# Order of the last expert tile's work, of the first late block's combines and of row transposes in a fused expert kernel

### Which function is being tuned?

```python
xf = cond(x, itok, weights).reshape(-1, c)              # einsum('bct,bcd->bdt', x, w[subject])
top_p, top_i = jax.lax.top_k(softmax(xf @ gate_w.T), 2)
combine = zeros((n, 8)).at[arange(n)[:, None], top_i].set(top_p)
h = silu(einsum('nc,efc->enf', xf, expert_fc1)) * einsum('nc,efc->enf', xf, expert_fc2)
y = einsum('ne,enc->nc', combine, einsum('enf,ecf->enc', h, expert_proj))
shared = silu(xf @ shared_fc1.T) * (xf @ shared_fc2.T) @ shared_proj.T
y = y + sigmoid(xf @ shared_gate_w.T) * shared
return x + y
```

### What does the change do?

There are three parts. In the last expert tile, ScalarE's gates and VectorE's products stand one or two places earlier among the forms of the first late block. In that block, the combines with numbers 2 to 5 stand after rows 3 to 6 of the first eight rows, number 6 stands ahead of the fourth chunk, and none stands ahead of the fifth and sixth. The slots of the row transposes after the second row begin one or two later, and the transposes of a single tile's hidden values come one slice later where `turned_late` isn't empty.

```diff
-            def turning(order, starts=(0, 4, 11, 15, 22)):
+            def turning(order, starts=(0, 4, 12, 17, 23)):
...
                     up_slice(i + 1, 0, 0, k)
-                    if k == 0:
+                    if k == (1 if turned_late(i) else 0):
                         single_transpose(i)
...
             act.wait_ge(ex.o_full, ROW0[XT - 1])
-            late_x_hi(0, P1)
-            late_x_hi(0, P6)
-            for j, p in enumerate((P7, P5, P2)):
-                expert_gate(XT - 1, j)
+            for at, p in enumerate((P1, P6, P7)):
                 late_x_hi(0, p)
-            late_x_hi(0, P4)
-            late_x_hi(0, P3)
+                expert_gate(XT - 1, at)
+            for p in (P5, P2, P4, P3):
+                late_x_hi(0, p)
...
             late_x_lo(0, P1)
+            expert_hidden(XT - 1, 0)
             late_x_lo(0, P6)
+            expert_hidden(XT - 1, 1)
             late_sum(0, 3)
-            for j, p in enumerate((P7, P5, P2)):
-                expert_hidden(XT - 1, j)
+            expert_hidden(XT - 1, 2)
+            for p in (P7, P5, P2, P4, P3):
                 late_x_lo(0, p)
-            late_x_lo(0, P4)
-            late_x_lo(0, P3)
...
                 for r in range(HROWS):
                     if r:
                         late_row(b, 0, r)
-                    if r % 2 == 0:
-                        ahead = 2 if b else 0
-                        at_least(dve, late.o_kept, b * TEAMS * HROWS + min(r, ahead + r // 2) + 1)
-                        late_pick(HROWS * b + ahead + r // 2)
+                    if r in ((2, 4, 6) if b else (0, 2, 3, 4, 5, 6)) or (b and r == 0):
+                        t = 2 + r // 2 if b else max(r - 1, 0)
+                        at_least(dve, late.o_kept, b * TEAMS * HROWS + min(r, t) + 1)
+                        late_pick(HROWS * b + t)
                 for j in range(TEAM):
-                    if b == 0:
-                        late_pick(BT + j)
-                    elif j != 1:
+                    if b and j != 1 or not b and j == 0:
                         late_pick(HROWS * b + 6 + j // 2)
```

### What did one profiled run look like?

How to read it: one execution, slowest core, us unless ns; L and a number is a source line. 1 busy time by engine, 2 the same in 40 slices (tenths; PEclk the granted TensorE clock), 3 DMA queues, 4 the chain that set the end, 5 groups by cost and what they waited for, 6 DMA issues and landing times.

```text
span 1248.4 us, 17261 instructions
## 1 busy us (share of the span) xinstructions
PE 1229.7 (99%) x6198; PEld 1024.0 (82%) x6198; DVE 816.0 (65%) x1330; ACT 463.3 (37%) x765; POOL 267.2 (21%) x356
## 2 busy tenths in 40 slices
PE   7999999999999999999999999999999999999998
PEld 5788888888888999988888888889787887887887
DVE  4544554368763777776666666567678778778675
ACT  4332232220111566665555554445314214213211
POOL 3267875000001111121111111110231130130110
PEclk9999999999999999999999999999999999999999
DMA  8478887112206667776666566743795875875843
GB/s 291 150 290 310 276 309 283 59 68 102 101 17 225 223 225 252 248 261 208 211 211 206 194 218 209 267 144 122 266 344 171 295 260 172 279 259 168 293 136 102
DMA packets 105411, 262.94 MB, mean 211 GB/s; under 512 B 11090, under 2 KB 11218, under 8 KB 100850
## 3 DMA queue, kind: packets, MB, share of 16 engines
q1 hardware_dynamic: 68130, 164.87, 37.4%
q0 software_dynamic: 13872, 54.27, 13.3%
q10 hardware_dynamic: 23328, 42.74, 10.4%
HBM read 195.52 MB, written 66.32 MB: 210 GB/s over the span
## 4 chain that ended last, share of the span: by engine, by line
PE 90%; DVE 5%; DMA 1%; issue 1%; ACT 1%; POOL 1%; POOLq 0%; SPq 0%; DVEq 0%; ACTq 0%
PE bank_h L934 40%; PE bank_o L934 24%; PE bank_h L1193 9%; PE bank_t L1193 7%; PE bank_t L911 2%; PE bank_h L1075 2%; PE bank_t L934 2%; PE bank_t L861 1%; DMA w_early<-late_up 1%; PE bank_o L871 1%; DVE h_lo L1714 0%; DMA picked<-x 0%; DVE h_sb L1710 0%; PE bank_h L871 0%; PE bank_h L853 0%
## 5 line engine op out<-in xcount | busy, mean ns | idle before, releaser
L934 PE MATMUL bank_h<-x_hi,w_hi 128*128 128x512 f32 (+1 forms) x768 | 278.7, 363 | 0.0
L934 PE MATMUL bank_h<-x_hi,w_lo 128*128 128x512 f32 (+1 forms) x768 | 272.2, 354 | 0.0
L934 PE MATMUL bank_h<-x_lo,w_hi 128*128 128x512 f32 (+1 forms) x768 | 272.1, 354 | 0.0
L819 POOL DMA_INDIRECT rows<-xf_rows,token_of x71 | 69.0, 972 | 551.7 <-PE bank_t L911 370.0
L934 PE MATMUL bank_o<-wp_hi,h_hi 128*128 128x512 f32 (+1 forms) x442 | 180.8, 409 | 1.1 <-DVE h_lo L1714 1.1
L934 PE MATMUL bank_o<-wp_lo,h_hi 128*128 128x512 f32 (+1 forms) x442 | 178.0, 403 | 0.0
L934 PE MATMUL bank_o<-wp_hi,h_lo 128*128 128x512 f32 (+1 forms) x442 | 177.9, 403 | 0.0
L934 PEld LDWEIGHTS bank_h<-x_hi,w_lo 128*128 128x128 f32 x768 | 145.2, 189 | 20.6
L934 PEld LDWEIGHTS bank_h<-x_hi,w_hi 128*128 128x128 f32 x768 | 145.5, 189 | 18.4 <-DVE x_lo L1718 0.7
L934 PEld LDWEIGHTS bank_h<-x_lo,w_hi 128*128 128x128 f32 x768 | 145.5, 190 | 17.6
L1832 DVE TENSOR_TENSOR w_lo<-raw,w_hi 128x640 fp32r<-128x640 f32 (+1 forms) x116 | 93.4, 835 | 40.0 <-ACT w_hi L1255 40.0
(11 more groups left out here) (266 smaller groups left out, 2318.1 us busy)
## 6 DMA issues: line engine op xcount, KB each, us to landing
raw<-ew SPq DMA_DIRECT2D x29, 1408.0 KB
w_early<-late_up ACTq DMA_DIRECT2D x69, 256.0 KB
slot_rows<-res SPq DMA_DIRECT2D x32, 512.0 KB, 3.3
rawp<-ewp SPq DMA_DIRECT2D x29, 512.0 KB
x_hi<-late_up ACTq DMA_DIRECT2D x46, 256.0 KB, 3.7
x_lo<-late_up ACTq DMA_DIRECT2D x46, 256.0 KB
xt_in<-xf_transposed SPq DMA_DIRECT2D x11, 1024.0 KB, 7.7
late_up<-raw POOLq DMA_DIRECT2D x6, 1792.0 KB, 7.9
```

Source lines behind the costliest of these rows:

```text
L819: pool.indirect_dma_start(rows[:, row % 4, :], None, xf_dram, bass.IndirectOffsetOnAxis(token_of[:, HALF_OF[row]:HALF_OF[row] + 1].bitcast ...
L934: mm = pe.matmul(dst, a, m, start=(first and i == 0), stop=(last and i == 2))
```

### What were the times without the change?

| | before |
|---|---|
| median of 3 executions | 1251.62 us (1249.94 to 1253.24) |
| profiled execution, its own time | 1250.27 us |
| its span | 1248.4 us |
| TensorE matmuls busy | 1229.7 us (99%) |
| VectorE busy | 816.0 us (65%) |
| ScalarE busy | 463.3 us (37%) |
| GpSimd busy | 267.2 us (21%) |
| granted clock of TensorE | 1.0 of full |
| transfers | 262.94 MB, mean 211 GB/s |

### What happened to the run time?

Change in run time: -0.17%.

| | before | after |
|---|---|---|
| median, in alternation (20 executions each) | 1252.07 us (1249.94 to 1254.14) | 1249.64 us (1247.21 to 1253.07) |
| ratio after to before | | 0.9983, 95% interval 0.9976 to 0.9990 |
| span of the profiled execution | 1248.4 us | 1247.2 us |
| TensorE matmuls busy | 1229.7 us | 1230.8 us |

The change makes the kernel about 2.1 us faster by the ratio (0.17%, by the interval 1.3 to 3.0 us); the medians differ by 2.4 us. That is within 0.3%, and the median lies in the forecast range of 1246.8 to 1252.2 us, which holds the median of the kernel before, too.

A forecast was written before the change was run, and what follows sets the result against it. TensorE was taken to bound the kernel, so only its waits could be won: 0.9 + 1.9 + 0.4, about 3.2 us, less 0.7 us for the narrow fourth chunk, gave 1249.1 us, between 1246.8 and 1252.2 us.

The forecast's parts named there:

- What bounds the kernel: Whole span: TensorE is busy nearly throughout, so the change can win only TensorE's waits in the places it touches.
- the four places named: TensorE's waits: 2.5 us for h2's sum, 1.1 us for h_lo, 0.4 us in row transposes, 0.3 us at a single tile's transpose.
- The last expert tile: Last expert tile: h_lo comes over 1 us earlier with a form and the sum behind it; 0.9 us of waiting go.
- Nothing comes back behind it: After the last expert tile: forms moved back are needed only some microseconds later, so no gain is lost there.
- The combines: First late block, fifth and sixth chunks: two TensorE waits for VectorE, 1.9 us, go as combines move between the rows before.
- The tight place: Fourth chunk, two more combines (3.1 us) ahead: third addition's result there about 934.3 us, needed about 934.6; just fits.
- the 0.7 us taken off: Deduction of 0.7 us from the summed gain of about 3.2 us, for a fourth chunk that fits so narrowly.
- Late gathers, the strongest way to the other side: Moved combines: gathered rows land some 3 us late with transfer engines full, costing TensorE 5 us; about 1253.5 us.
- The transpose slots: Row and single-tile transposes: new slots give at most 0.5 us; 0.4 us booked as gain.

### Why was the prediction right, and where a step of it was wrong?

The forecast was 1249.1 us, about 2.5 us under the kernel before. Measured were 1249.64 us and a ratio of 0.9983 (0.9976 to 0.9990), about 2.1 us. The outcome has two main causes, and they add. TensorE no longer waits 1.9 us in the first late block (1.6 and 0.3 us, in its fifth and sixth chunks) for a VectorE that was in combines and the sums behind them: with only the combines moved the kernel took 0.9987 of before (0.9974 to 0.9999). And it no longer waits 0.9 us for VectorE's products in the last expert tile: with only that work moved it took 0.9984 (0.9972 to 0.9996). With both and the old transpose slots it took 0.9973 (0.9962 to 0.9984). The third part, the new transpose slots, takes some of this back: in the traces the expert tiles are 0.65 us longer.

The stretches below are read from one trace of each kernel, between the places where TensorE begins a stage.

*What bounds the kernel: right.* The forecast took TensorE's own waits as all that could be won. In the four places named, 3.5 us of waits went, and 1.2 us of new ones came: 2.3 us, about what the kernel gained. TensorE's busy time rose by 1.1 us in the meantime (1229.7 to 1230.8), so the busy share would have told nothing. The Trainium skill, in "Perfetto Trace Analysis", section "Identifying the Most-Contended Engine", says that the matmul busy share is no good measure of the distance to the roofline; these traces agree, as it reads 99% before and after, and the busy time rose while the span fell by 1.2 us.

*The last expert tile: right, mis-sized a little.* The forecast was that 0.9 us of waiting for h_lo (the low part of the tile's hidden values) go, once a form and a sum stand behind it on VectorE and not ahead of it. They went (0.2 us of such waits are left over the whole run), and the stretch from the last tile but one to the first late product fell from 25.24 to 24.04 us, by 1.20 us rather than 0.9. The listed wait is the smaller figure because it is counted from the modelled end of the matmul ahead. By the starts TensorE lost 1.1 us there: 1.21 us before, and 0.12 us after, from the last up product (L934 into bank_h) to the first down product (into bank_o):

```profile
874.41 0.28 PE L934 MATMUL bank_h<-x_hi,w_lo 128*128 128x256 f32 x1
875.62 0.47 PE L934 MATMUL bank_o<-wp_hi,h_hi 96*128 96x512 f32 x1 [0.93 <-DVE h_lo L1714]
```

```profile
875.41 0.28 PE L934 MATMUL bank_h<-x_hi,w_lo 128*128 128x256 f32 x1
875.53 0.40 PE L934 MATMUL bank_o<-wp_hi,h_hi 96*128 96x512 f32 x1
```

VectorE's work on h_lo in the kernel before and then after, each with start and duration (L1925 and L1923 are forms, L1911 and L1909 sums, L1714 and L1712 h_lo):

```profile
868.16 1.23 DVE L1925 TENSOR_TENSOR x_lo<-xt_in,x_hi 128x1024 fp32r<-128x1024 f32 x1 [0.82 <-ACT x_hi L1255]
869.30 1.22 DVE L1925 TENSOR_TENSOR w_lo<-raw,w_hi 128x1024 fp32r<-128x1024 f32 x1
870.43 1.22 DVE L1911 TENSOR_TENSOR raw<-raw,xt_in 128x1024 f32<-128x1024 f32 x1
...
875.05 0.43 DVE L1714 TENSOR_TENSOR h_lo<-h_sb,h_hi 128x256 fp32r<-128x256 f32 x1
```

```profile
869.15 1.23 DVE L1923 TENSOR_TENSOR x_lo<-xt_in,x_hi 128x1024 fp32r<-128x1024 f32 x1 [0.81 <-ACT x_hi L1255]
...
872.74 1.22 DVE L1923 TENSOR_TENSOR w_lo<-raw,w_hi 128x1024 fp32r<-128x1024 f32 x1
...
874.65 0.43 DVE L1712 TENSOR_TENSOR h_lo<-h_sb,h_hi 128x256 fp32r<-128x256 f32 x1
874.99 1.22 DVE L1909 TENSOR_TENSOR raw<-raw,xt_in 128x1024 f32<-128x1024 f32 x1
```

The second h_lo, for which TensorE's first down products wait, began at 875.05 us in the one and at 874.65 us in the other, although everything of the kernel after stood 1.0 us later there.

*Nothing comes back behind it: right for the forms, open for the weights.* The forecast was that the forms moved back are needed only some microseconds later. TensorE's first forty late products took 8.61 us before and after, and no wait of it for VectorE is listed between 880 and 926 us in the kernel after. The whole of the three late chunks took 30.16 us before and 30.48 us after, but between 30.16 and 31.93 us over seven traces, with no order by what was changed. The transfer engines are full there (share 1.03 from 903 to 926 us before and after), and TensorE's waits there, of 0.5 us or less before and after and of up to 1.1 us in another trace, are for weights from memory or put down to no other engine. Whether some of the 1.2 us came back in this way can't be told.

*The combines: right, mis-sized a little.* The forecast was that the fifth and sixth chunks' 1.9 us of waiting for VectorE go once its combines stand among the rows before, less 0.7 us for a fourth chunk that has two more combines ahead of it and just fits: 1.2 us. The two waits in the kernel before (L1954 is the sum h2 of the chunk's products):

```profile
945.74 0.50 PE L1193 MATMUL bank_h<-w_hi,x_lo 128*128 128x512 f32 x1 [1.59 <-DVE raw L1954]
...
955.86 0.50 PE L1193 MATMUL bank_h<-w_hi,x_lo 128*128 128x512 f32 x1 [0.29 <-DVE raw L1954]
```

They are gone with the change. Chunks four to six became 1.76 us shorter, and the rows behind them 0.37 us longer, the same in all three kernels that have the moved combines: 1.4 us net. The tight place was seen rightly. The addition that the fourth chunk's last product needs was to be there at about 934.3 us against 934.6 us. It started at 934.19 and took 0.69 us, and the product came at 934.93 us, some 0.3 us late. From the combine at 925.41 us on, which waited 0.31 us for its gathered rows, no other wait of VectorE is listed in this trace up to that addition; without the 0.31 us, by these durations, it would have been there at 934.57 us, just in time. TensorE there, in the kernel after:

```profile
934.39 0.39 PE L1193 MATMUL bank_h<-w_hi,x_lo 128*128 128x512 f32 x1
934.93 0.50 PE L1193 MATMUL bank_h<-w_hi,x_lo 128*128 128x512 f32 x1 [0.15 <-issue]
```

The 0.37 us in the rows were not foreseen, so that the 0.7 us taken off is near the 0.3 and 0.37 us found only by chance. In the trace after, a row's addition on VectorE (at 967.41 us) stands on the chain that releases TensorE there, behind a form for the next block (w_lo) and a combine (rawp, L1933):

```profile
962.99 1.13 DVE w_lo L1923
...
964.79 0.67 DVE rawp L1933
...
967.41 0.76 DVE res L1980
...
968.21 2.35 PE bank_h L934 x9
```

That this chain is the whole of the 0.37 us is read from the trace and wasn't tried by a run.

*Late gathers, the strongest way to the other side: a tenth of what was feared.* The forecast's rival was that the gathered rows for the moved combines land some 3 us late, for 5 us of TensorE. One combine waited 0.31 us, and no other waited, though the transfer engines were full (share 1.03 from 903 to 926 us) while the first of the rows were under way. Those 0.31 us are the ones by which the fourth chunk missed its place.

*The transpose slots: wrong.* The forecast booked 0.4 us of gain for the later slots of the row transposes, since the profile had 0.4 and 0.3 us of waits at the transposes. These waits did go, but the change makes six new ones of 0.2 us: the expert tiles became 0.65 us longer, and 0.95 us with the slots moved alone. The forecast looked only at who waits for the transposes' buffers, and not at what stands behind the transposes on ScalarE. In a quad ahead of a single tile there are five rows to transpose. ScalarE splits the fifth, converts a weight piece, and only then copies the quad's output rows out of the banks into which the single tile's up products go. ScalarE before and then after, at the end of the first such quad (the x_hi row is the fifth row's split; this quad's last gate, the first row shown, came only 0.06 us later in the trace after, so about 0.27 us of the split's 0.33 us are the change's):

```profile
570.31 0.60 ACT L1388 ACTIVATE g_sb<-bank_h 128x512 f32<-128x512 f32 x1 [2.44 <-PE bank_h L934]
...
578.60 0.60 ACT L1255 ACTIVATE x_hi<-bank_t 128x512 fp32r<-128x512 f32 x1 [1.48 <-PE bank_t L911]
579.10 0.62 ACT L1255 ACTIVATE wp_hi<-rawp 96x512 fp32r<-96x512 f32 x1
579.62 1.06 ACT L1255 ACTIVATE res<-bank_h 128x512 f32<-128x512 f32 x2
```

```profile
570.37 0.60 ACT L1388 ACTIVATE g_sb<-bank_h 128x512 f32<-128x512 f32 x1 [2.44 <-PE bank_h L934]
...
578.93 0.60 ACT L1255 ACTIVATE x_hi<-bank_t 128x512 fp32r<-128x512 f32 x1 [1.24 <-PE bank_t L911]
579.42 0.62 ACT L1255 ACTIVATE wp_hi<-rawp 96x512 fp32r<-96x512 f32 x1
579.94 1.06 ACT L1255 ACTIVATE res<-bank_h 128x512 f32<-128x512 f32 x2
```

And TensorE's first up product of the single tile after it, with the new wait:

```profile
580.56 0.39 PE L934 MATMUL bank_o<-wp_hi,h_lo 128*128 128x512 f32 x1
581.15 0.40 PE L934 MATMUL bank_h<-w_hi,h_hi 128*128 128x352 f32 x1 [0.21 <-ACT res L1255]
```

With the fifth row's start alone put back from 23 to 22 and the other moves of the transposes kept, in one execution, all six waits are gone and the expert tiles take 0.35 us less than before. So these other moves (the third and fourth rows' slots, and the single tile's transpose) are worth some tenths of a us, and the fifth row's costs 1.0 to 1.3 us (from 0.35 us shorter to 0.65 or 0.95 us longer).

So the total came near in part by luck. By the stretches of the two traces, the last tile gave 1.2 us where 0.9 were booked, the combines 1.4 us where 1.2 were booked, and the slots took 0.65 us where a gain of 0.4 was booked: 1.9 us and not 2.5. The slots' term is wrong by about 1 us, and gains that were booked too low hide half of it. The range, 1246.8 to 1252.2 us, is wide beside all of this: it holds the median before, 1252.07 us, and could not have told the slots' loss from a gain.

### What carries over to other kernels?

Where one engine is busy for 99% of the span, price a reordering by that engine's own waits in the stage, and then ask of every instruction that moves not only who waits for it, but what stands behind it in its consumer's order: here a transpose one slot later held a copy that freed a bank, and cost 1.0 to 1.3 us where waits of 0.7 us were to be removed. Parts of a change that act in different stages can be timed alone and, here, their ratios multiply within their intervals. The wait that a profile lists can be smaller than what the engine loses (0.93 us listed, 1.1 us by the starts), so the size of a gain is better read from the starts. Gains of a tenth of a per cent are read by comparing stretches whose other code is the same, since the stretches that wait for memory differed by more than that between executions.

### What did the runs show of the hardware that was not expected?

Where the transfer engines are full, the same code took different times from one execution to the next: the first three late chunks took between 30.16 and 31.93 us in seven traces, with waits of TensorE for weights of 0.2 us in all in the kernel before and of up to 1.1 us in another. The late blocks after the first took between 274.7 and 276.3 us, at a mean share of 0.64 to 0.66. That weights land late by different amounts is read from these waits and wasn't tested. ScalarE, SyncE and GpSimd all start transfers in that stretch. The Trainium skill, in "DMA: Bandwidth & Descriptors", section "Issuing engines are not separate DMA queues", says that transfers started by different engines run on the same 16 engines and interleave; the trace agrees, as the queues of all three share the full engines there (kernel before, 903 to 926 us; packets, MB, share of 16 engines; q1 is SyncE's, q10 ScalarE's, q0 GpSimd's, by the transfers issued):

```profile
q1 hardware_dynamic: 1868, 4.71, 54.7%
q10 hardware_dynamic: 1396, 2.53, 29.9%
q0 software_dynamic: 493, 1.60, 18.5%
```
